# Where a step's maxima are taken in VectorE's order: from the end of the step before to the head of the step that uses them

## The chip, the core and the metric

One Trainium2 chip, one of its cores. The metric is the device time of one execution in microseconds (us), lower is better. The engines are named as in the profile: PE is TensorE's matmuls, PEld its weight loads, DVE is VectorE, ACT ScalarE, POOL GpSimd and SP SyncE, which issues the transfers.

## The reference, cut to what matters

```python
def reference(x, itok_B_0_30, L0_cond_weights, L0_ffn_W_base, L0_ffn_b_base, L0_ffn_W_gate, L0_ffn_A, L0_ffn_B):
    # x is (32, 128, 2048) float32
    w = L0_cond_weights[itok_B_0_30]                     # (32, 128, 128), one matrix for each batch element
    y = jnp.einsum('bct,bcd->bdt', x, w)                 # conditioning
    result = jnp.einsum('bnd,od->bno', y, W_base) + b_base
    probs = softmax(jnp.einsum('bnd,ed->bne', y, W_gate))
    top_p, top_i = top_k(probs, 2)                       # 2 of 8 experts, rank 16 each
    route_w = one-hot sum of the two, weighted by top_p / sum(top_p)
    h = jnp.einsum('bnd,erd->bner', y, A)
    delta = jnp.einsum('bner,eor->bno', h * route_w[..., None], B)
    return x + result + delta * SCALING
```

## The kernel before, in words

The 2048 input features are cut into two halves, k = 0 and k = 1, and the 32 batch elements into 16 pairs. A step n (0 to 31) handles one pair with one half: steps 0 to 15 take k = 0 and write partial sums to a scratch tensor, steps 16 to 31 take k = 1, add the partial sums, route the tokens and add the low-rank delta. Between step 15 and step 16 the weights of the second half are loaded, scaled and transposed (the turn). Every float32 matmul is made of three float16 matmuls on high and low parts (`three`, lines 995 to 997), after scaling by powers of two.

The large product of a step is a Strassen-like scheme: seven products q = 0 to 6 for each half s = 0 and 1 of the output, twelve matmuls of 512 columns each (`product`). Its four results for each s (C11, C12, C21, C22) are finished on VectorE by `finish(n, s, c)`: one instruction that reads a bank of PSUM and a copy (L716) and one that multiplies with the weights' scales (L720, all its operands in SBUF). GpSimd adds each finished tile to the residual (`add_r`, L429), and in steps 0 to 15 also adds the bias to each residual tile ahead of it (`add_bias`, L419).

Every engine works through a list of its own that is written out by hand, in order, and waits on semaphores. What matters here is how the conditioning of the next step is prepared, in this chain:

- `find_maxima(n + 1)` on VectorE: the largest absolute value of each row of x (L659, 128 x 2048) and of the conditioning weights (L661, 128 x 256) of step n + 1, into `amax`. It signals `amax_ready`.
- `transpose_maxima(n + 1)` on TensorE (L1067): one small matmul in its list right behind `product(n, 0, 0)` and `make_features(n)`, ahead of the other products of step n. It waits for `amax_ready` and signals `amax_tr`.
- `find_top(n + 1)` on VectorE, right behind `features(n)` (L728, which needs the matmuls of `make_features(n)` into bank_h); `spread_maxima(n + 1)` on TensorE behind the third product; `scale_x(n + 1)` on VectorE; `split_x_hi` on ScalarE (L466, L467); `split_x_lo` on VectorE (L684, L686).
- `cond(n + 1, ...)` on TensorE, from behind the sixth product of step n on. It waits for the last instruction of `split_x_lo` (tile w_cond_parts, L686).

In steps 16 to 30 VectorE also does the routing (`route_tokens`, `weigh_features`) between `find_top` and the first `finish`, TensorE transposes the weighed features (`transpose_hw`, L1095) behind the fifth product, and ScalarE copies them (L611) ahead of its `split_x_hi`.

In the kernel before, VectorE takes `find_maxima(n + 2)` near the end of step n, between the last `s_lower` and `finish(n, 1, C12)`:

```python
                    s_lower(n + 1, S3)
                if n + 2 < NSTEP:
                    find_maxima(n + 2)
                finish(n, 1, C12)
```

x of step n + 2 has been loaded by then (SyncE issues it early in step n, once `split_x_lo` of step n + 1 has freed the buffer).

Of the kernel before, what the change touches and what calls it, by code (L numbers as in the profile page):

```python
# [13 lines left out]
NSTEP = 2 * NP  # L14
# [38 lines left out]
def adaln_ffn_kernel(nc, x, idx, w_cond, w_base, b_base, w_gate, a_lora, b_lora, out):  # L53
# [4 lines left out]
    with ExitStack() as ctx:  # L58
# [584 lines left out]
        def _(dve):  # L643
            links = [0]

            def link(ins):
                links[0] += 1
                ins.then_inc(dve_chain, 1)
                dve.wait_ge(dve_chain, links[0])
# [5 lines left out]
            def find_maxima(n):  # L655
                if n > 0:
                    dve.wait_ge(amax_tr, n)
                dve.wait_ge(x_in, 16 * (n + 1))
                nc.vector.tensor_reduce(amax[:, 0:2], X[:, :, :], AX_X, ALU.max, apply_absolute_value=True)  # L659
                dve.wait_ge(wc_in, 32 * (n + 1))  # L660
                nc.vector.tensor_reduce(amax[:, 2:4], WC[:, :, :], AX_X, ALU.max,  # L661
                                        apply_absolute_value=True).then_inc(amax_ready, 1)

            def find_top(n):
                dve.wait_ge(amax_tr, n + 1)
                link(nc.vector.tensor_reduce(amax_top[:, :], BC[0:4, 0:P], AX_X, ALU.max))
                power_of_two(top_pow2[:, :], amax_top[:, :], top_clamped[:, :])
                if n > 0:
                    dve.wait_ge(amax_spread, n)
                nc.vector.tensor_scalar(top_diag[:, :], ident[0:4, 0:4], top_pow2[:, :], None,  # L670
                                        ALU.mult).then_inc(amax_top_ready, 1)
# [35 lines left out]
            def finish(n, s, c):  # L707
                m = 8 * n + 4 * s + c
                src, at, q, copy, op = ((BY[0], 0, 2, P1_COPY, ALU.add), (BY[1], 0, 5, U2_COPY, ALU.add),
                                        (BX[s], 2, 6, P4_COPY, ALU.subtract), (BX[s], 1, 6, P5_COPY, ALU.add))[c]  # L710
                _, o = tile_of(m % 8)
                dve.wait_ge(prod_done, n_prod(n, s, q))
                dve.wait_ge(p_copied, n_copy(n, s, copy))
                if m >= 2:
                    dve.wait_ge(r_added, m - 1)
                nc.vector.scalar_tensor_tensor(out=TM[:, m % 2, :], in0=src[:, :],  # L716
                                               scalar=y_inv[:, n % 2, c // 2:c // 2 + 1],
                                               in1=PC[:, at, :], op0=ALU.mult, op1=op).then_inc(t_done, 1)
                dve.wait_ge(t_done, m + 1)
                nc.vector.tensor_tensor(TM[:, m % 2, :], TM[:, m % 2, :], inv_w[:, o:o + Q],  # L720
                                        ALU.mult).then_inc(r_ready, 1)

            def features(n):
                dve.wait_ge(h_done, n + 1)
                if 0 < n <= NP:
                    dve.wait_ge(h_out, 16 * n)
                for i in range(2):
                    ins = nc.vector.scalar_tensor_tensor(out=h[:, i, :], in0=BH[:, i * HW:(i + 1) * HW],  # L728
                                                         scalar=y_inv[:, n % 2, i:i + 1], in1=inv_ag[:, :],
                                                         op0=ALU.mult, op1=ALU.mult)  # L730
                if n < NP:
                    ins.then_inc(h_ready, 1)
                else:
                    link(ins)
                    dve.wait_ge(h_in, 16 * (n - NP + 1))
                    ins = nc.vector.tensor_tensor(h[:, :, :], h[:, :, :], h0[:, :, :], ALU.add)
                    ins.then_inc(h_ready, 1)
                    dve.wait_ge(h_ready, n + 1)
# [31 lines left out]
            def weigh_features(n):  # L770
                if n > NP:
                    dve.wait_ge(hwT_filled, n - NP)
                for i in range(2):
                    ins = nc.vector.tensor_tensor(
                        hw[:, i, :].rearrange("p (e r) -> p e r", e=E),
                        h[:, i, 0:ER].rearrange("p (e r) -> p e r", e=E),
                        route[:, i, :].rearrange("p (e a) -> p e a", a=1).to_broadcast([P, E, R]), ALU.mult)
                link(ins)
                link(nc.vector.tensor_tensor(hw[:, :, :], hw[:, :, :],
                                             inv_b[:, :].rearrange("p (a n) -> p a n", a=1).to_broadcast([P, 2, P]),  # L780
                                             ALU.mult))
                link(nc.vector.tensor_reduce(hw_max[:, :, :], hw[:, :, :], AX_X, ALU.max, apply_absolute_value=True))
                power_of_two(hw_pow2[:, :, :], hw_max[:, :, :], hw_clamped[:, :, :])
                link(nc.vector.reciprocal(hw_rpow2[:, :, :], hw_pow2[:, :, :]))
                if n > NP:
                    dve.wait_ge(d_added, 8 * (n - NP))
                link(nc.vector.tensor_scalar(hw_inv[:, :], hw_pow2[:, :, 0], 1.0 / TOP, None, ALU.mult))
                nc.vector.scalar_tensor_tensor(out=hw[:, :, :], in0=hw[:, :, :], scalar=TOP,
                                               in1=hw_rpow2[:, :, :].to_broadcast([P, 2, P]),
                                               op0=ALU.mult, op1=ALU.mult).then_inc(hw_ready, 1)  # L790

            def split_hwT_lo(n):
                dve.wait_ge(hwT_hi, n - NP + 1)
                nc.vector.scalar_tensor_tensor(out=hwT[:, 1, :], in0=BD[:, 0:2 * P], scalar=1.0, in1=hwT[:, 0, :],
                                               op0=ALU.mult, op1=ALU.subtract).then_inc(hwT_ready, 1)
# [130 lines left out]
            w_sums_and_lower(6)  # L926
            w_sums_and_lower(7)

            find_maxima(1)
            for n in range(NSTEP):  # L930
                more, second = n + 1 < NSTEP, n >= NP
                features(n)
                if more:
                    find_top(n + 1)
                if second:
                    route_tokens(n)
                    weigh_features(n)
                finish(n, 0, C11)
                if more:
                    scale_x(n + 1)  # L940
                if second:
                    split_hwT_lo(n)
                if more:
                    split_x_lo(n + 1, 0)
                    split_x_lo(n + 1, 1)
                finish(n, 0, C12)
                if second:
                    add_delta(n, 0)
                finish(n, 0, C21)
                finish(n, 0, C22)  # L950
                if second:
                    add_delta(n, 1)
                if more:
                    s_lower(n + 1, A11)
                    s_lower(n + 1, S1)
                if second:
                    add_delta(n, 2)
                if more:
                    sum_s2(n + 1)
                    s_lower(n + 1, A12)  # L960
                if second:
                    add_delta(n, 3)
                finish(n, 1, C11)
                if more:
                    s_lower(n + 1, S2)
                if second:
                    add_delta(n, 4)
                if more:
                    sum_s4_s3(n + 1)
                    s_lower(n + 1, A22)  # L970
                if second:
                    add_delta(n, 5)
                if more:
                    s_lower(n + 1, S4)
                    s_lower(n + 1, S3)
                if n + 2 < NSTEP:
                    find_maxima(n + 2)
                finish(n, 1, C12)
                if second:
                    add_delta(n, 6)  # L980
                    add_delta(n, 7)
                finish(n, 1, C21)
                finish(n, 1, C22)
                if n == NP - 1:
                    dve.wait_ge(r_added, 8 * NP)
                    w_scales(NU)
                    for g in range(NU, 2 * NU):
                        if g + 1 < 2 * NU:
                            w_scales(g + 1)
                        w_sums_and_lower(g)  # L990
# [232 lines left out]
```

## Time and profile before

| | |
|---|---|
| time, median of 3 runs | 1655.7 us (1655.53 to 1656.45) |
| profiled execution, its own time | 1655.53 us |
| its span, first to last instruction | 1653.7 us |
| mean granted TensorE clock | 0.973 of full |
| PE busy | 1530.8 us, 93% |
| DVE busy | 1301.4 us, 79% |
| POOL busy | 615.8 us, 37% |
| ACT busy | 595.5 us, 36% |
| chain that ended last | PE 76%, DVE 15%, ACT 4% |

The busy shares are averages over stages that differ. Steps 0 to 15 fill about 119 to 796 us of the span, the turn the stretch up to 869 us, and steps 16 to 31 the rest; what one edit is worth has to be read from the stage in which it lies. In a timeline a row starts with its start and its duration; a wait ahead of it stands in square brackets with what ended it.

### The profile page before, as it was taken

To read this page: it belongs to the slowest core of one execution; us is meant where nothing else is said; L and a number is where in the kernel's file an instruction comes from. 1 tells how busy PE (TensorE), PEld (TensorE's weight loads), DVE (VectorE), ACT (ScalarE), POOL (GpSimd) and SP (SyncE) were. 2 spreads that over 40 slices of the span, in tenths; PEclk is the share of its full clock that TensorE was granted. 3 is DMA by queue.
4 is the path that set the end of the run, shared out by engine and by line. 5 is a ranking of instruction groups with operands and counts; after the bars stand their busy time and mean duration, and the time that the engine had idled before them with its cause. 6 is when DMAs were issued, how large, how long until landed. Compare 5 with 4: busy or idle time off the path is not lost.

```text
span 1653.7 us, 25726 instructions
## 1 busy us (share of the span) xinstructions
PE 1530.8 (93%) x9539; PEld 832.7 (50%) x9539; DVE 1301.4 (79%) x2234; ACT 595.5 (36%) x996; POOL 615.8 (37%) x467
## 2 busy tenths in 40 slices
PE   5359999999999999999659999999999999999998
PEld 4245555555555555555454555545554554554553
DVE  4777888888888888888776888888888888888874
ACT  6563333333333333333583322333332233333231
POOL 2253555555555555555461212212221221221222
PEclk9679999999999999999889999999999999999999
DMA  5243444444444444444622334434324443332432
GB/s 193 87 143 90 134 134 134 135 135 132 134 133 132 128 135 134 135 135 137 212 89 79 93 99 134 133 98 129 111 82 121 134 119 111 122 102 84 135 106 70
DMA packets 102911, 201.87 MB, mean 122 GB/s; under 512 B 10874, under 2 KB 24186, under 8 KB 102266
## 3 DMA queue, kind: packets, MB, share of 16 engines
q1 hardware_dynamic: 102786, 200.22, 39.4%
q8 instruction: 76, 1.25, 0.3%
q14 instruction: 49, 0.40, 0.1%
HBM read 128.96 MB, written 71.22 MB: 121 GB/s over the span
## 4 chain that ended last, share of the span: by engine, by line
PE 76%; DVE 15%; ACT 4%; issue 4%; DMA 1%; POOL 1%; SPq 0%; POOLq 0%; ACTq 0%; DVEq 0%
PE bank_x L995 9%; PE bank_x L996 9%; PE bank_x L997 9%; PE bank_y L997 8%; PE bank_y L996 8%; PE bank_y L995 8%; PE bank_h L997 3%; PE bank_h L995 3%; PE bank_h L996 3%; PE bank_z L997 3%; PE bank_z L995 3%; PE bank_z L996 3%; PE bank_c L995 2%; PE bank_c L996 2%; PE bank_c L997 2%
## 5 line engine op out<-in xcount | busy, mean ns | idle before, releaser
L429 POOL TENSOR_TENSOR x_res<-x_res,t_sums 128x512 f32<-128x512 f32 x256 | 344.7, 1349 | 924.6 <-DVE t_sums L720 769.7
L995 PE MATMUL bank_x<-TT,s_parts 128*128 128x512 f16 x768 | 293.1, 382 | 13.3 <-POOL TT L413 7.5
L996 PE MATMUL bank_x<-TT,s_parts 128*128 128x512 f16 x768 | 292.8, 381 | 0.0
L997 PE MATMUL bank_x<-TT,s_parts 128*128 128x512 f16 x768 | 292.6, 381 | 0.0
L995 PE MATMUL bank_y<-TT,s_parts 128*128 128x512 f16 x768 | 291.1, 379 | 0.0
L996 PE MATMUL bank_y<-TT,s_parts 128*128 128x512 f16 x768 | 291.1, 379 | 0.0
L997 PE MATMUL bank_y<-TT,s_parts 128*128 128x512 f16 x768 | 291.1, 379 | 0.0
L506 ACT ACTIVATE p_copies<-bank_x,y_inv 128x512 f32<-128x512 f32 x128 | 87.4, 683 | 440.5 <-PE bank_x L997 346.6
L491 ACT ACTIVATE s_parts<-a_full 128x512 f16<-128x512 f32 x224 | 141.0, 630 | 270.6 <-DVE a_full L698 123.3
L720 DVE TENSOR_TENSOR t_sums<-t_sums,inv_w 128x512 f32<-128x512 f32 x256 | 218.7, 854 | 8.8
L419 POOL TENSOR_TENSOR x_res<-x_res,BT 128x512 f32<-128x512 f32 x128 | 199.3, 1557 | 1.2
L693 DVE TENSOR_TENSOR s_parts<-a_full,s_parts 128x512 f16<-128x512 f32 x224 | 192.0, 885 | 3.0 <-ACT s_parts L491 3.0
L716 DVE SCALAR_TENSOR_TENSOR t_sums<-bank_y,y_inv,p_copies 128x512 f32<-128x512 f32 x128 | 95.3, 745 | 78.2 <-PE bank_y L997 77.3
L995 PEld LDWEIGHTS bank_x<-TT,s_parts 128*128 128x128 f16 x768 | 75.3, 98 | 96.2 <-issue 15.3
L997 PEld LDWEIGHTS bank_x<-TT,s_parts 128*128 128x128 f16 x768 | 75.5, 98 | 91.8 <-issue 1.9
L997 PEld LDWEIGHTS bank_y<-TT,s_parts 128*128 128x128 f16 x768 | 75.2, 98 | 90.6
L716 DVE SCALAR_TENSOR_TENSOR t_sums<-bank_x,y_inv,p_copies 128x512 f32<-128x512 f32 x128 | 95.2, 744 | 30.7 <-PE bank_x L997 30.7
L996 PEld LDWEIGHTS bank_x<-TT,s_parts 128*128 128x128 f16 x768 | 75.4, 98 | 82.0 <-issue 1.4
L996 PEld LDWEIGHTS bank_y<-TT,s_parts 128*128 128x128 f16 x768 | 75.1, 98 | 81.7
L995 PEld LDWEIGHTS bank_y<-TT,s_parts 128*128 128x128 f16 x768 | 75.2, 98 | 81.2
L995 PE MATMUL bank_c<-w_cond_parts,x_parts 128*128 128x128 f16 x512 | 93.0, 220 | 23.7 <-DVE w_cond_parts L686 15.5
L474 ACT ACTIVATE a_full<-bank_c 128x512 f32<-128x512 f32 x128 | 76.1, 594 | 101.2 <-PE bank_c L997 101.2
(214 smaller groups left out, 2717.6 us busy)
## 6 DMA issues: line engine op xcount, KB each, us to landing
x<-in_x_dram SPq DMA_DIRECT2D x32, 1024.0 KB, 5.5
x_res<-in_x_dram SPq DMA_DIRECT2D x128, 256.0 KB, 3.7
part_scratch<-x_res SPq DMA_DIRECT2D x128, 256.0 KB, 3.0
x_res<-part_scratch SPq DMA_DIRECT2D x128, 256.0 KB, 4.0
out_dram<-x_res SPq DMA_DIRECT2D x128, 256.0 KB, 3.0
x_res<-in_L_ffn_W_base_dram SPq DMA_DIRECT2D x12, 512.0 KB, 4.6
w_cond<-in_L_cond_weights_dram SPq DMA_DIRECT2D x64, 64.0 KB, 3.9
a_full<-in_L_ffn_W_base_dram SPq DMA_DIRECT2D x8, 512.0 KB, 4.7
```

The costliest lines, as they stand in the source:

```text
L419: link(nc.gpsimd.tensor_tensor(XR[:, xr_slot(m), :], XR[:, xr_slot(m), :], bias[:, o:o + Q], ALU.add))
L429: nc.gpsimd.tensor_tensor(XR[:, xr_slot(m), :], XR[:, xr_slot(m), :], TM[:, m % 2, :], ALU.add).then_inc(r_added, 1)
L474: nc.scalar.activation(AF[:, u, :], BC[:, :], ACT.Copy, scale=Y_DOWN).then_inc(af_copied, 1)
L491: nc.scalar.activation(SO[:, slot(n, q), 0, :, :], quads(AF[:, af_of[q], :]), ACT.Copy).then_inc(s_hi, 1)
L506: nc.scalar.activation(PC[:, at, :], src[:, :], ACT.Copy, scale=y_inv[:, par, row:row + 1]).then_inc(p_copied, 1)
L693: nc.vector.tensor_tensor(SO[:, slot(n, q), 1, :, :], quads(AF[:, af_of[q], :]), SO[:, slot(n, q), 0, :, :], ALU.subtract).then_inc(s_lo, 1)
L716: nc.vector.scalar_tensor_tensor(out=TM[:, m % 2, :], in0=src[:, :], scalar=y_inv[:, n % 2, c // 2:c // 2 + 1], in1=PC[:, at, :], op0=ALU. ...
L720: nc.vector.tensor_tensor(TM[:, m % 2, :], TM[:, m % 2, :], inv_w[:, o:o + Q], ALU.mult).then_inc(r_ready, 1)
L995: nc.tensor.matmul(dst, lhs[0], rhs[0], start=start, stop=False, skip_group_check=chained)
L996: nc.tensor.matmul(dst, lhs[0], rhs[1], start=False, stop=False, skip_group_check=chained)
L997: return nc.tensor.matmul(dst, lhs[1], rhs[0], start=False, stop=stop, skip_group_check=chained)
```

## The change

`find_maxima(n + 2)` is taken out of the end of step n on VectorE, `find_maxima(n + 1)` is put at the head of step n, ahead of `features(n)`. The call ahead of the loop goes into the loop as its first call. The number of calls (32), their operands and all other engines' lists are the same.

```diff
@@ -926,9 +926,10 @@
             w_sums_and_lower(6)
             w_sums_and_lower(7)
 
-            find_maxima(1)
             for n in range(NSTEP):
                 more, second = n + 1 < NSTEP, n >= NP
+                if more:
+                    find_maxima(n + 1)
                 features(n)
                 if more:
                     find_top(n + 1)
@@ -973,8 +974,6 @@
                 if more:
                     s_lower(n + 1, S4)
                     s_lower(n + 1, S3)
-                if n + 2 < NSTEP:
-                    find_maxima(n + 2)
                 finish(n, 1, C12)
                 if second:
                     add_delta(n, 6)
```

## Rows read from the trace of the kernel before

**Rows 1.** Busy time by stretch (length, PE, PEld, DVE, ACT, POOL, granted clock, DMA share, GB/s).
```profile
338.00:760.00 422.00, 422.00 (x2666) 221.09 (x2665) 340.43 (x434) 143.77 (x230) 233.10 (x162) 1.00 0.43 132
1200.00:1600.00 400.00, 391.68 (x2385) 201.32 (x2384) 336.30 (x662) 123.11 (x204) 86.56 (x66) 1.00 0.38 111
```

**Rows 2.** Waits (us, times, longest): TensorE's; VectorE's of 130 to 760 us.
```profile
PE bank_c L995 <- DVE w_cond_parts L686: 15.5, 15, 1.2
...
DVE h L728 <- PE bank_h L997: 15.2, 15, 1.0
```

**Rows 3.** Timeline of TensorE around the head of a step below 16.
```profile
371.70 0.38 PE L997 MATMUL bank_y<-TT,s_parts 128*128 128x512 f16 x1
...
374.29 0.38 PE L997 MATMUL bank_x<-TT,s_parts 128*128 128x512 f16 x1
...
379.88 0.22 PE L997 MATMUL bank_h<-FT,s_parts 128*128 128x136 f16 x1
379.94 0.27 PE L1067 MATMUL bank_c<-ident,amax 128*4 128x128 f32 x1
```

**Rows 4.** Timeline of VectorE over the same stretch.
```profile
371.50 2.27 DVE L659 TENSOR_REDUCE amax<-x 128x2 f32<-128x2048 f32 x1
373.69 0.40 DVE L661 TENSOR_REDUCE amax<-w_cond 128x2 f32<-128x256 f32 x1
...
374.79 0.69 DVE L720 TENSOR_TENSOR t_sums<-t_sums,inv_w 128x512 f32<-128x512 f32 x1
375.40 0.74 DVE L716 SCALAR_TENSOR_TENSOR t_sums<-bank_x,y_inv,p_copies 128x512 f32<-128x512 f32 x1
376.18 1.26 DVE L720 TENSOR_TENSOR t_sums<-t_sums,inv_w 128x512 f32<-128x512 f32 x1
...
378.14 0.99 DVE L720 TENSOR_TENSOR t_sums<-t_sums,inv_w 128x512 f32<-128x512 f32 x1
380.14 0.63 DVE L728 SCALAR_TENSOR_TENSOR h<-bank_h,y_inv,inv_ag 128x136 f32<-128x136 f32 x2 [1.01 <-PE bank_h L997]
```

**Rows 5.** Timeline of GpSimd over the same stretch.
```profile
375.62 1.27 POOL L429 TENSOR_TENSOR x_res<-x_res,t_sums 128x512 f32<-128x512 f32 x1 [6.40 <-DVE t_sums L720]
376.85 1.72 POOL L419 TENSOR_TENSOR x_res<-x_res,BT 128x512 f32<-128x512 f32 x1
```

**Rows 6.** Timeline of TensorE around the head of step 23.
```profile
1211.42 0.38 PE L997 MATMUL bank_x<-TT,s_parts 128*128 128x512 f16 x1
...
1217.07 0.27 PE L1067 MATMUL bank_c<-ident,amax 128*4 128x128 f32 x1
...
1231.74 0.23 PE L995 MATMUL bank_c<-w_cond_parts,x_parts 128*128 128x128 f16 x1 [1.02 <-DVE w_cond_parts L686]
```

**Rows 7.** Timeline of VectorE over the same stretch.
```profile
1212.76 0.74 DVE L716 SCALAR_TENSOR_TENSOR t_sums<-bank_x,y_inv,p_copies 128x512 f32<-128x512 f32 x1
...
1214.92 1.27 DVE L720 TENSOR_TENSOR t_sums<-t_sums,inv_w 128x512 f32<-128x512 f32 x1
1217.27 0.63 DVE L728 SCALAR_TENSOR_TENSOR h<-bank_h,y_inv,inv_ag 128x136 f32<-128x136 f32 x2 [1.08 <-PE bank_h L997]
...
1230.13 1.28 DVE L684 SCALAR_TENSOR_TENSOR x_parts<-x,xw_scale,x_parts 128x1024 f16<-128x1024 f32 x1 [0.39 <-ACT w_cond_parts L467]
```

**Rows 8.** Timeline of ScalarE in step 23.
```profile
1228.17 0.38 ACT L611 ACTIVATE hwT<-bank_d 128x256 f16<-128x256 f32 x1 [0.93 <-PE bank_d L1095]
1228.66 1.15 ACT L466 ACTIVATE x_parts<-x,xw_scale 128x1024 f16<-128x1024 f32 x1
```

**Rows 9.** Timelines of VectorE and GpSimd at both ends of the turn.
```profile
792.50 2.27 DVE L659 TENSOR_REDUCE amax<-x 128x2 f32<-128x2048 f32 x1
...
799.65 2.81 POOL L429 TENSOR_TENSOR x_res<-x_res,t_sums 128x512 f32<-128x512 f32 x2
...
802.49 0.17 DVE L652 TENSOR_SCALAR row_clamped<-row_sum 128x2 f32<-128x2 f32 x1 [2.38 <-POOL x_res L429]
...
876.40 0.63 DVE L728 SCALAR_TENSOR_TENSOR h<-bank_h,y_inv,inv_ag 128x136 f32<-128x136 f32 x2 [9.10 <-PE bank_h L997]
```

## The prediction

> **What bounds the kernel now.** I read the busy time by stretch first, then the waits of TensorE and VectorE, then the timelines around one head of a step in each half. In steps 0 to 15 TensorE is busy in 422.00 of 422.00 us at a clock of 1.00 [rows 1]: it never waits, so every wait that is new there is paid in full. In steps 16 to 31 it idles about 1 us a step, 15 times, 15.5 us in all, and always for the same thing: the first matmul of the next step's conditioning waits for VectorE's w_cond_parts [rows 2]. VectorE has time to spare on average, but it works in bursts. At a head it idles some 1 us until the matmuls of `make_features` end, 15.2 us over 15 heads (n = 1 to 15) [rows 2] and 1.08 us at head 23 [rows 7], which stands for the 14 heads n = 17 to 30. The reader should see that this 1 us is all the room there is at the new place, while `find_maxima` takes 2.59 us: 371.50 to 373.69 + 0.40 = 374.09 [rows 4].
>
> **What the change removes and adds.** No instruction is added or lost; 30 calls change place, those for the heads n = 1 to 30. The call for n = 0 stays where it was, ahead of `features(0)`, and costs nothing. Queued behind it on VectorE at the new place are `features(n)` and `find_top(n + 1)`; on TensorE `transpose_maxima(n + 1)` waits for it, and all products of step n but the first stand behind that.
>
> *Heads 1 to 15: what is gained at the old place.* The product that C12 needs ends at 371.70 + 0.38 = 372.08 [rows 3]; VectorE comes to C12 only behind the maxima, at about 374.0 [rows 4]. It will now come at 372.12 (VectorE starts 0.04 us behind TensorE: the matmuls into bank_h end at 379.88 + 0.22 = 380.10, L728 starts at 380.14 [rows 3, 4]; I take 0.04 for a signal the other way too). But the product for C21 and C22 ends at 374.29 + 0.38 = 374.67 [rows 3], so C21 cannot start before 374.71, only 0.69 us sooner than the 375.40 of now [rows 4]. Of 2.6 us taken away, 0.7 us at most reaches the end of the step; the rest becomes a wait for TensorE.
>
> *What lies between C21 and the new place.* L720 takes 0.69 us alone (at 374.79), but when GpSimd is in the middle of an instruction it ends 0.55 us behind GpSimd's end: the one at 376.18 ends at 377.44, GpSimd's add at 375.62 + 1.27 = 376.89; the one at 378.14 ends at 379.13, GpSimd's bias add at 376.85 + 1.72 = 378.57 [rows 4, 5]. GpSimd starts an add 0.14 us behind the L720 that feeds it (375.48 to 375.62), and the bias add follows 1.23 us behind that start [rows 5]. With these I run the new order by hand. L720 follows its L716 by 0.78 us, and the next instruction is issued 0.08 us ahead of the end.
> C12: L716 at 372.12, L720 372.90 to 373.59. GpSimd: add 373.73 to 375.00, bias add 374.96 to 376.23.
> C21: L716 at 374.71, L720 issued at 375.49, blocked by the bias add, ends 376.78. GpSimd: add 376.92 to 378.19.
> C22: L716 at 376.70, L720 issued at 377.48, blocked by that add, ends 378.74.
> Maxima: 378.66 to 381.25. The transpose starts at 381.29, where it now starts at 379.94 [rows 3].
> The wait is **1.35 us a head, 15 heads: 20.3 us**, in full, as TensorE has no slack there. Later waits of the step do not grow, since VectorE is only 1.03 us late at L728 (381.17 against 380.14).
>
> Bounds of this term: if the bias add does not get in C21's way, C22 ends 0.61 us sooner and the wait is 0.74 us (11.1 us). Below that, with no blocking at all, the four instructions take 2.78 us from 374.71 to 377.49 and the maxima are ready at 380.08: 0.18 us a head, 2.7 us.
>
> The Trainium skill, page "SBUF — State Buffer", section "Who interferes with whom", says that a VectorE instruction with two SBUF inputs and a GpSimd instruction that reads SBUF shut each other out for a whole instruction; the rows agree (1.26 against 0.69 us). The same section says that `tensor_reduce` never contends on this chip. By that the moved maxima keep their 2.59 us wherever they fall and nothing is to be added to the sum; by the opposite rule the time would be that of the third rival.
>
> *Heads 17 to 30.* There are no bias adds here. The product for C21 ends at 1211.42 + 0.38 = 1211.80 [rows 6]. C21 starts now at 1212.76 [rows 7] behind the maxima, C12 and two delta adds; without the maxima these are through some 2.5 us sooner, so C21 will start at 1211.84. From C21's start to C22's end took 1214.92 + 1.27 - 1212.76 = 3.43 us [rows 7], with C22's L720 behind GpSimd's add, as it will be again. So C22 ends at 1215.27, the maxima run from 1215.19 to 1217.78, and the transpose starts at 1217.82, not 1217.07 [rows 6]: TensorE waits 0.75 us. That is not yet the cost, because TensorE waits for VectorE again at 1231.74 [rows 6]; the cost is how late w_cond_parts is. L728 is late by 1217.70 - 1217.27 = 0.43 us [rows 7]. But one link of the chain hangs on TensorE: ScalarE copies hwT at 1228.17, as soon as TensorE has transposed it, and starts L466 at 1228.66 [rows 8]; VectorE's L684 waits for ScalarE there [rows 7]. With TensorE 0.75 us late the copy runs from 1228.92 to 1229.30 and L466 starts at about 1229.24, 0.58 us late. So **0.58 us a head, 14 heads: 8.1 us**; the bounds are 0.43 (6.0 us) and 0.75 (10.5 us).
>
> *Head 16 and the turn.* At 876.40 VectorE has idled 9.10 us [rows 9], so the maxima cost nothing there; with a cover below 2.6 us they would. At the start of the turn VectorE waits for GpSimd's last add, which ends at 799.65 + 2.81 = 802.46 [rows 9]. Ten steps lie between the maxima at 371.50 [rows 4] and those at 792.50 [rows 9]: 421.00 us, 42.10 a step. In the new order the last add comes 0.14 us behind C22, 378.88 to 380.15; 421.00 us later that is 801.15. **1.3 us gained**, between 0 (the weights' transfers set the turn) and 2.6 (all of the maxima).
>
> Sum: 20.3 + 8.1 - 1.3 = 27.1 us on the profiled execution's own 1655.53, so 1682.6 us, 1683. The median of the runs, 1655.7, lies 0.2 us above that execution. What a measurement of this kernel can tell from no change is 0.2%, 3.3 us.
>
> **The rivals.**
> 1. *No bias add in the way of C21*: 11.1 + 8.1 - 1.3 = 17.9, 1673 us. For it: the bias add starts only 0.53 us ahead of L720. Against it: GpSimd is idle before, and nothing else holds its add back.
> 2. *Nothing blocks and the maxima just fit*: 2.7 - 1.3 = 1.4, 1657 us, no change. For it: TensorE asks for the maxima 5.27 us after the product that C21 needs (374.67, 379.94), and 2.78 + 2.59 is 5.37. Against it: the blocked L720s of now.
> 3. *The reduce and GpSimd shut each other out*: GpSimd's last add, due at 378.88, would wait for L659 and then hold up L661 by some 1.3 us. Over 29 heads that adds 38 us: 1721 us. Against it: none of the rows shows a reduce drawn out; none shows one beside an add either.
> 4. *The clock falls in the new waits*: a product of twelve matmuls takes 374.29 - 371.70 = 2.59 us [rows 3], and at 1.2 instead of 2.4 GHz as much again; over 29 heads 75 us, 1758 us. Against it: with waits of 1.02 us in each step the clock stays at 1.00 [rows 1, 6].
> 5. *Faster*: TensorE's wait for w_cond_parts goes, because VectorE comes to `features` with less behind it. 1.02 x 14 + 1.3 = 15.6 us gained, 1640 us. It decides only if L728 can start before 1216.2; against it, L728 waits for its matmuls until 1217.23 now [rows 7], and they do not move forward.
>
> **How the numbers follow.** The forecast has a chance of 0.70 and a range of its own of 1679 us (20.3 + 6.0 - 2.6) to 1686 us (20.3 + 10.5 - 0). Rival 1 has 0.10, rival 2 0.07, rival 3 0.05, rival 4 0.03, rival 5 0.05. The range of 1670 to 1688 takes in the forecast and rival 1 (down to 11.1 + 6.0 - 2.6 = 14.5 us) and leaves 0.20 outside. Faster 0.05, within 0.2% 0.07, slower 0.88.
>
> **What would show it.** In the profile after: L1067 with a new wait for VectorE's amax, 1.35 us in 15 heads and 0.75 us in 14; a step below 16 of 43.45 us instead of 42.10, a step above 16 longer by 0.58 us; TensorE's wait for w_cond_parts down from 1.02 to some 0.85 us; VectorE's idle time ahead of L728 gone; L659 still at 2.27 us; C21's L720 at 1.3 us below step 16. I am wrong if VectorE still idles ahead of `features`, if TensorE has no new wait, or if L659 is drawn out.

## The result, and the profile after

The changed kernel takes 1682.74 us (median of 4, 1681.62 to 1683.14), the kernel before beside it 1655.62 us: a ratio of 1.0162, 95% interval 1.0144 to 1.0179. It is slower by 27.1 us. The line numbers of the profile after are one lower from TensorE's part of the kernel on (L1066 is the transpose, L994 to L996 the matmuls); those of VectorE's helpers are as before.

The first view is the busy time of the two stretches of [rows 1], with the same columns:

```profile
338.00:760.00 422.00, 409.82 (x2602) 214.87 (x2601) 334.00 (x419) 139.34 (x223) 218.90 (x157) 1.00 0.42 130
1200.00:1600.00 400.00, 387.82 (x2362) 198.89 (x2361) 332.85 (x659) 123.95 (x207) 85.50 (x65) 1.00 0.37 111
```

TensorE, which filled the first stretch, now misses 12 us of it, and the clock is still 1.00. Who it waited for stands in its waits over the whole execution (us in total, times, longest):

```profile
PE bank_c L1066 <- DVE amax L661: 27.0, 29, 1.2
PE bank_c L994 <- DVE w_cond_parts L686: 12.2, 15, 1.0
```

The first row is new, 29 waits for the 29 heads in question; the second stood at 15.5 us in [rows 2]. The timelines of a head below 16 answer to [rows 3 to 5]. VectorE:

```profile
377.38 0.75 DVE L716 SCALAR_TENSOR_TENSOR t_sums<-bank_y,y_inv,p_copies 128x512 f32<-128x512 f32 x1 [0.54 <-PE bank_y L996]
378.16 0.69 DVE L720 TENSOR_TENSOR t_sums<-t_sums,inv_w 128x512 f32<-128x512 f32 x1
379.97 0.75 DVE L716 SCALAR_TENSOR_TENSOR t_sums<-bank_x,y_inv,p_copies 128x512 f32<-128x512 f32 x1 [1.11 <-PE bank_x L996]
380.75 1.28 DVE L720 TENSOR_TENSOR t_sums<-t_sums,inv_w 128x512 f32<-128x512 f32 x1
381.96 0.74 DVE L716 SCALAR_TENSOR_TENSOR t_sums<-bank_x,y_inv,p_copies 128x512 f32<-128x512 f32 x1
382.73 1.26 DVE L720 TENSOR_TENSOR t_sums<-t_sums,inv_w 128x512 f32<-128x512 f32 x1
383.91 2.27 DVE L659 TENSOR_REDUCE amax<-x 128x2 f32<-128x2048 f32 x1
386.11 0.40 DVE L661 TENSOR_REDUCE amax<-w_cond 128x2 f32<-128x256 f32 x1
386.44 0.61 DVE L728 SCALAR_TENSOR_TENSOR h<-bank_h,y_inv,inv_ag 128x136 f32<-128x136 f32 x2
```

GpSimd:

```profile
379.00 1.26 POOL L429 TENSOR_TENSOR x_res<-x_res,t_sums 128x512 f32<-128x512 f32 x1 [4.52 <-DVE t_sums L720]
380.22 1.26 POOL L419 TENSOR_TENSOR x_res<-x_res,BT 128x512 f32<-128x512 f32 x1
382.18 1.26 POOL L429 TENSOR_TENSOR x_res<-x_res,t_sums 128x512 f32<-128x512 f32 x1 [0.69 <-DVE t_sums L720]
384.07 1.27 POOL L429 TENSOR_TENSOR x_res<-x_res,t_sums 128x512 f32<-128x512 f32 x1 [0.63 <-DVE t_sums L720]
```

TensorE's transpose:

```profile
386.57 0.27 PE L1066 MATMUL bank_c<-ident,amax 128*4 128x128 f32 x1 [1.21 <-DVE amax L661]
```

The reader should see three things. VectorE now stands idle where the maxima were: 0.54 us ahead of C12 and 1.11 us ahead of C21, for products that had been finished by the time it came in [rows 4]. The idle time ahead of L728 is gone. C21's L720 at 380.75 is drawn out to 1.28 us, because GpSimd's bias add of 380.22 is under way (experiment 1 shows that it is the cause). And L659 keeps its 2.27 us although a GpSimd add (384.07) lies wholly inside it.

The same in a head above 16, which answers to [rows 6 to 8]. VectorE, TensorE, ScalarE:

```profile
1234.67 0.75 DVE L716 SCALAR_TENSOR_TENSOR t_sums<-bank_x,y_inv,p_copies 128x512 f32<-128x512 f32 x1 [1.09 <-PE bank_x L996]
...
1238.03 2.27 DVE L659 TENSOR_REDUCE amax<-x 128x2 f32<-128x2048 f32 x1
...
1240.55 0.61 DVE L728 SCALAR_TENSOR_TENSOR h<-bank_h,y_inv,inv_ag 128x136 f32<-128x136 f32 x2
...
1253.52 1.28 DVE L684 SCALAR_TENSOR_TENSOR x_parts<-x,xw_scale,x_parts 128x1024 f16<-128x1024 f32 x1 [0.52 <-ACT w_cond_parts L467]
```

```profile
1240.68 0.27 PE L1066 MATMUL bank_c<-ident,amax 128*4 128x128 f32 x1 [0.62 <-DVE amax L661]
...
1255.13 0.23 PE L994 MATMUL bank_c<-w_cond_parts,x_parts 128*128 128x128 f16 x1 [0.80 <-DVE w_cond_parts L686]
```

```profile
1251.78 0.38 ACT L611 ACTIVATE hwT<-bank_d 128x256 f16<-128x256 f32 x1 [1.28 <-PE bank_d L1094]
1252.06 1.14 ACT L466 ACTIVATE x_parts<-x,xw_scale 128x1024 f16<-128x1024 f32 x1
```

The starts of L728 (one for each step) divide the span of the profiled execution into pieces that add up to it. In brackets stands the distance between two starts, where most agree:

| piece, us | before | after | difference |
|---|---|---|---|
| up to L728 of step 0 | 127.54 | 125.89 | -1.65 |
| L728 of step 0 to that of 15 (a step) | 631.50 (42.10) | 651.88 (43.48, the first 43.15) | +20.38 |
| the turn, L728 of 15 to that of 16 | 117.36 | 118.13 | +0.77 |
| L728 of step 16 to that of 31 (a step) | 730.57 (48.69, the last 48.86) | 738.27 (49.25, the first 49.14, the last 48.85) | +7.70 |
| from L728 of step 31 to the end | 46.73 | 46.73 | 0.00 |

### The profile page after: what moved, and what is told of

It reads as the page before. It is cut to its first block, busy times and chain, and to the rows that moved or that the text cites. A ratio compares the mean times of both kernels' runs of the same rounds, so it can differ in the third digit from the quotient of the medians.

```text
span 1680.9 us, 25726 instructions
## 1 busy us (share of the span) xinstructions
PE 1536.2 (91%) x9539; PEld 833.5 (50%) x9539; DVE 1310.5 (78%) x2234; ACT 593.9 (35%) x996; POOL 603.9 (36%) x467
## 3 DMA queue, kind: packets, MB, share of 16 engines
q8 instruction: 76, 1.25, 0.3%
## 4 chain that ended last, share of the span: by engine, by line
PE 75%; DVE 13%; issue 6%; ACT 4%; DMA 1%; POOL 0%; SPq 0%; POOLq 0%; DVEq 0%; ACTq 0%
PE bank_y L995 9%; PE bank_y L996 9%; PE bank_y L994 9%; PE bank_x L994 9%; PE bank_x L996 8%; PE bank_x L995 8%; DVE amax L659 4%; PE bank_z L996 3%; PE bank_z L995 3%; PE bank_z L994 3%; DVE t_sums L716 3%; PE bank_c L994 2%; PE bank_c L995 2%; PE bank_c L996 2%; ACT TT L516 1%
## 5 line engine op out<-in xcount | busy, mean ns | idle before, releaser
L429 POOL TENSOR_TENSOR x_res<-x_res,t_sums 128x512 f32<-128x512 f32 x256 | 340.2, 1329 | 963.0 <-DVE t_sums L720 809.3
L994 PE MATMUL bank_x<-TT,s_parts 128*128 128x512 f16 x768 | 292.9, 381 | 13.4 <-POOL TT L413 7.4
L996 PE MATMUL bank_x<-TT,s_parts 128*128 128x512 f16 x768 | 292.6, 381 | 0.0
L996 PE MATMUL bank_y<-TT,s_parts 128*128 128x512 f16 x768 | 291.1, 379 | 0.0
L994 PE MATMUL bank_y<-TT,s_parts 128*128 128x512 f16 x768 | 291.0, 379 | 0.0
L720 DVE TENSOR_TENSOR t_sums<-t_sums,inv_w 128x512 f32<-128x512 f32 x256 | 223.3, 872 | 8.8
L419 POOL TENSOR_TENSOR x_res<-x_res,BT 128x512 f32<-128x512 f32 x128 | 191.9, 1499 | 1.3
L716 DVE SCALAR_TENSOR_TENSOR t_sums<-bank_y,y_inv,p_copies 128x512 f32<-128x512 f32 x128 | 95.8, 748 | 95.4 <-PE bank_y L996 94.4
L716 DVE SCALAR_TENSOR_TENSOR t_sums<-bank_x,y_inv,p_copies 128x512 f32<-128x512 f32 x128 | 95.5, 746 | 63.7 <-PE bank_x L996 63.7
L994 PEld LDWEIGHTS bank_x<-TT,s_parts 128*128 128x128 f16 x768 | 75.4, 98 | 96.2 <-issue 15.1
L996 PEld LDWEIGHTS bank_x<-TT,s_parts 128*128 128x128 f16 x768 | 75.5, 98 | 91.6 <-issue 1.8
L996 PEld LDWEIGHTS bank_y<-TT,s_parts 128*128 128x128 f16 x768 | 75.1, 98 | 90.6
L994 PEld LDWEIGHTS bank_y<-TT,s_parts 128*128 128x128 f16 x768 | 75.1, 98 | 81.2
L994 PE MATMUL bank_c<-w_cond_parts,x_parts 128*128 128x128 f16 x512 | 93.0, 220 | 20.4 <-DVE w_cond_parts L686 12.2
```

The lines of the kernel that those rows point to most:

```text
L419: link(nc.gpsimd.tensor_tensor(XR[:, xr_slot(m), :], XR[:, xr_slot(m), :], bias[:, o:o + Q], ALU.add))
L429: nc.gpsimd.tensor_tensor(XR[:, xr_slot(m), :], XR[:, xr_slot(m), :], TM[:, m % 2, :], ALU.add).then_inc(r_added, 1)
L994: nc.tensor.matmul(dst, lhs[0], rhs[0], start=start, stop=False, skip_group_check=chained)
L996: return nc.tensor.matmul(dst, lhs[1], rhs[0], start=False, stop=stop, skip_group_check=chained)
```

## The experiments

All ratios are to the kernel before, run beside them. "A step" is the distance between two starts of L728 (or its successor in the line count).

**1. The bias add out of C21's way.** GpSimd's list in the changed kernel:

```diff
                     for j in range(8):
-                        if j < 7:
+                        if j < 6:
                             add_bias(8 * n + j + 1)
+                        if j == 5:
+                            add_bias(8 * n + 7)
                         add_r(8 * n + j)
```

> The changed kernel, but GpSimd takes the bias add of each step's last tile ahead of the add for C12, where it idles now, instead of behind it. My theory: that bias add holds up C21's L720 by 0.61 us in heads 1 to 15, so without it C22 and the maxima end 0.61 us sooner. TensorE's wait for the maxima falls from 1.38 to some 0.77 us, the step below 16 from 43.48 to 42.87 us, the whole by 9 us to 1673.5 us; steps above 16 stay at 49.25 us. Rival: the maxima are late for another reason (the GpSimd add that follows C21, or the reduce beside GpSimd), then the step stays at 43.48 us and the time at 1683 us.

Measured: 1674.34 us, ratio 1.0109 (1.0092 to 1.0125); the step below 16 takes 42.82 us, the one above 16 49.25. VectorE at a head of this kernel (L718 is the former L716, L722 the former L720, L661 the former L659):

```profile
377.90 0.75 DVE L718 SCALAR_TENSOR_TENSOR t_sums<-bank_x,y_inv,p_copies 128x512 f32<-128x512 f32 x1 [0.67 <-PE bank_x L998]
378.68 0.69 DVE L722 TENSOR_TENSOR t_sums<-t_sums,inv_w 128x512 f32<-128x512 f32 x1
379.29 0.75 DVE L718 SCALAR_TENSOR_TENSOR t_sums<-bank_x,y_inv,p_copies 128x512 f32<-128x512 f32 x1
380.07 1.20 DVE L722 TENSOR_TENSOR t_sums<-t_sums,inv_w 128x512 f32<-128x512 f32 x1
381.20 2.27 DVE L661 TENSOR_REDUCE amax<-x 128x2 f32<-128x2048 f32 x1
```

C21's second instruction is back at 0.69 us, and from C21's start to the maxima's it takes 3.30 us instead of 3.94. Of the 1.38 us that a head below 16 costs, 0.66 came from where that one GpSimd instruction stood.

**2. Only the small reduce at the head.** The kernel before, with `find_maxima` cut in two; the large reduce stays at the end of the step before:

```diff
-            find_maxima(1)
+            find_x_maxima(1)
             for n in range(NSTEP):
                 more, second = n + 1 < NSTEP, n >= NP
+                if more:
+                    find_w_maxima(n + 1)
                 features(n)
...
                 if n + 2 < NSTEP:
-                    find_maxima(n + 2)
+                    find_x_maxima(n + 2)
```

> The kernel before, with only the small reduce over the conditioning weights (L661, 0.40 us) moved to the head; the large one (2.27 us) stays at the end of the step before. My theory: the head has about 1 us of room, so 0.40 us there is free: 1655.6 us, steps of 42.10 and 48.69 us, no wait of TensorE for amax. Rival: whatever stands at the head costs in proportion (0.40 of 2.67 us, of the 27 us lost): 1659.7 us.

Measured: 1655.21 us (median of 10), ratio 0.9997 (0.9987 to 1.0006); steps of 42.10 and 48.69 us. VectorE at a head (L667 the small reduce, L734 the former L728):

```profile
377.01 0.41 DVE L667 TENSOR_REDUCE amax<-w_cond 128x2 f32<-128x256 f32 x1
378.41 0.63 DVE L734 SCALAR_TENSOR_TENSOR h<-bank_h,y_inv,inv_ag 128x136 f32<-128x136 f32 x2 [0.99 <-PE bank_h L1005]
```

The place is not dear as such: 0.41 us, which fits into the 1 us that VectorE idled there, is free.

**3. TensorE asks later.** The changed kernel, TensorE's list:

```diff
                 make_features(n)
-                if more:
+                if more and second:
                     transpose_maxima(n + 1)
                 for q in range(1, NPROD):
                     product(n, 0, q)
+                    if q == 1 and more and not second:
+                        transpose_maxima(n + 1)
```

> The changed kernel, but in steps 0 to 15 TensorE's transpose of the maxima stands one product (2.6 us) later in its list, behind the second product instead of ahead of it; steps 16 to 31 as they are. My theory: TensorE loses its time only by standing in front of the transpose; with 2.6 us more to do first it finds the maxima ready, and VectorE has 3.9 us of idle time behind find_top, so nothing else comes late. Step below 16 back to 42.10 us, the whole near 1682.7 - 20.7 = 1662 us, the step above 16 still 49.25 us. Rival: what costs is VectorE being late itself (at features, or by more blocking with GpSimd); then moving the transpose changes little and the time stays within a few us of 1683.

Measured: 1661.65 us, ratio 1.0034 (1.002 to 1.0048). Steps below 16 are back at 42.10 us (but for the first, 43.16, in which L728 comes late once), those above 16 stay at 49.25. VectorE of this kernel:

```profile
377.81 2.27 DVE L659 TENSOR_REDUCE amax<-x 128x2 f32<-128x2048 f32 x1
380.01 0.40 DVE L661 TENSOR_REDUCE amax<-w_cond 128x2 f32<-128x256 f32 x1
380.34 0.61 DVE L728 SCALAR_TENSOR_TENSOR h<-bank_h,y_inv,inv_ag 128x136 f32<-128x136 f32 x2
381.98 0.28 DVE L666 TENSOR_REDUCE amax_top<-bank_c 4x1 f32<-4x128 f32 x1 [1.03 <-PE bank_c L1066]
```

VectorE is as burdened as in the changed kernel: no idle time ahead of L728. Yet TensorE loses nothing there. VectorE's lateness by itself is harmless in these steps; their 20 us were lost because the one small matmul that needs the maxima stood in TensorE's list ahead of work that was ready.

**4. The chain above 16 shortened.** The kernel before (maxima at the old place); VectorE's and ScalarE's lists in steps 16 to 30. `finish` calls its new argument between L716 and L720; `find_scales` is L675 to L677, `add_x` L678 and L679. Steps 0 to 15 keep VectorE's old order (the `else` for them is left out below).

```diff
-                finish(n, 0, C11)
-                if more:
-                    scale_x(n + 1)
-                if second:
-                    split_hwT_lo(n)
-                if more:
-                    split_x_lo(n + 1, 0)
-                    split_x_lo(n + 1, 1)
+                if more and second:
+                    finish(n, 0, C11, lambda: find_scales(n + 1))
+                    add_x(n + 1)
+                    split_x_lo(n + 1, 0)
+                    split_hwT_lo(n)
+                    split_x_lo(n + 1, 1)
...
+                if more:
+                    split_x_hi(n + 1, 0)
                 if n >= NP:
                     act.wait_ge(hwT_filled, n - NP + 1)
                     nc.scalar.activation(hwT[:, 0, :], BD[:, 0:2 * P], ACT.Copy).then_inc(hwT_hi, 1)
                 if more:
-                    split_x_hi(n + 1, 0)
                     split_x_hi(n + 1, 1)
```

> The kernel before (maxima at the old place), with the chain to w_cond_parts shortened in steps 16 to 30: VectorE computes the scales (L675 to L677) between the two instructions of the first finish, ahead of the GpSimd add that blocks L677 (1.11 us where it takes about 0.15 alone), ScalarE takes its first high part ahead of the copy of hwT, and VectorE the first low part ahead of the low part of hwT. My theory of steps above 16: only this chain makes TensorE wait, 1.02 us a step; it gets about 1.5 us shorter, the wait goes, step 47.67 us instead of 48.69, the whole 1655.6 - 15.3 = 1640 us. Rival: TensorE then waits for something else of VectorE's (the first finish comes 0.5 us later, hwT some 1 us later) and the time stays at 1655 us.

Measured: 1643.36 us, ratio 0.9924 (0.9907 to 0.9941); the step above 16 takes 47.87 us, not 47.67, and TensorE keeps a wait of 0.21 us. VectorE in the kernel before:

```profile
1227.50 1.12 DVE L677 TENSOR_SCALAR xw_scale<-rpow 128x4 f32<-128x4 f32 x1
...
1229.14 0.15 DVE L679 SCALAR_TENSOR_TENSOR y_inv<-pow 128x2 f32<-128x2 f32 x1
```

and in this one (L682 and L686 are the former L677 and L679):

```profile
1221.47 0.17 DVE L682 TENSOR_SCALAR xw_scale<-rpow 128x4 f32<-128x4 f32 x1
...
1222.75 1.23 DVE L686 SCALAR_TENSOR_TENSOR y_inv<-pow 128x2 f32<-128x2 f32 x1
```

The scales no longer wait for GpSimd, 0.17 us; GpSimd's add (1222.38 to 1223.96) now falls on y_inv, which had taken 0.15 us in these steps.

**5. Both together: maxima at the head, chain shortened.** The changed kernel with the diff of experiment 4.

> The changed kernel (maxima at the head) with the shortened chain to w_cond_parts of steps 16 to 30. My theory: there TensorE's wait of 0.76 us for the maxima was partly paid out of the wait of 1.02 us for w_cond_parts; with that wait gone the 0.76 us is paid in full, so a step above 16 takes 47.67 + 0.76 = 48.43 us (49.25 in the changed kernel), the step below 16 stays at 43.48, and the whole is 1682.7 - 1.0 - 14 x 0.82 = 1670 us. Rival: the lateness of VectorE is what costs in these steps, 0.43 to 0.58 us each as before, and the step takes 48.1 to 48.25 us: 1666 to 1668 us.

Measured: 1668.92 us, ratio 1.0081 (1.0064 to 1.0098); steps of 43.48 and 48.30 us. Of TensorE's 15 waits for w_cond_parts one of 0.2 us is left, and those for the maxima are as they were:

```profile
PE bank_c L1081 <- DVE amax L662: 26.9, 29, 1.2
```

48.30 lies between the two expectations. Experiment 9 settles it: TensorE's own step is 47.50 us, not 47.67, and 48.30 is 0.80 more. That is TensorE's late start at the transpose in full: it starts at 1232.60 where its place was 1231.81, 0.06 us behind the start of the last matmul of bank_h. In the changed kernel the same late start (1240.68 for 1239.90, 0.78 us) adds only 0.56 to the step, the rest being paid out of the other wait: the first matmul of the conditioning is 0.96 us late there (1255.13 for 1254.17), 1.18 in the kernel before. 47.50 + 0.78 + 0.96 makes the 49.25, and 47.50 + 1.18 the 48.69.

**6. One more reduce at the head.** The changed kernel; the extra result is used for nothing:

```diff
                 nc.vector.tensor_reduce(amax[:, 0:2], X[:, :, :], AX_X, ALU.max, apply_absolute_value=True)
+                if n > 1:
+                    link(nc.vector.tensor_reduce(row_sum[:, 0, :], X[:, :, 0:KH // 2], AX_X, ALU.max,
+                                                 apply_absolute_value=True))
```

> The changed kernel with one more reduce of 128 x 1024 behind the large one at each head, its result used for nothing: some 1.15 us more at the head (half of 2.27). My theory: at the head there is no room left in either kind of step, so it is paid in full: TensorE's wait for amax 2.5 and 1.9 us, steps of 44.6 and 50.4 us, 29 x 1.15 = 33 us more, 1716 us. Rival: part of it is absorbed above 16 by TensorE's wait for w_cond_parts, then 1700 to 1708 us.

Measured: 1725.57 us, ratio 1.0416 (1.0398 to 1.0433), almost 10 us more than I expected. The profiled execution took 1726.90 us. Above 16 a step takes 50.50 us, 1.25 more than in the changed kernel. Below 16 most take 44.73 us, again 1.25 more, but four of fifteen take 46.41. TensorE's waits, and then the busy time by stretch around a head of the common kind and one of the four (columns as in [rows 1]):

```profile
PE bank_c L1068 <- DVE amax L663: 63.3, 29, 2.5
```

```profile
214.00:218.00 4.00, 1.78 (x31) 1.60 (x28) 3.97 (x4) 0.00 (x0) 3.43 (x3) 1.00 0.63 201
218.00:224.00 6.00, 5.75 (x28) 2.60 (x29) 1.67 (x8) 0.69 (x1) 0.33 (x1) 1.00 0.17 47
258.00:263.00 5.00, 2.54 (x44) 2.35 (x41) 4.97 (x5) 0.40 (x1) 4.29 (x4) 1.00 0.57 193
263.00:268.00 5.00, 5.00 (x16) 1.98 (x17) 1.14 (x6) 0.56 (x1) 0.06 (x1) 0.66 0.10 36
```

Behind a wait of 2.5 us TensorE goes on at a granted clock of 0.66 in 263 to 268 us, that is partly at 1.2 GHz, while behind an equal wait at 218 us it keeps 2.4 GHz. The step loses 1.68 us more by it. 29 x 1.25 + 4 x 1.68 = 43 us, and 1682.7 + 43 = 1725.7, against 1726.9 for the execution in which the four were counted; how many there were in the others (1722.9 to 1726.9) is not known. Both parts are needed, and my fourth rival, which the change itself did not meet, exists one size up. What sets the four heads apart from the other eleven stays open. Above 16, with waits of 1.9 us, no step lost more than the 1.25.

**7. ScalarE's order alone.** The changed kernel with only the order of hwT's copy changed as in experiment 4 (ScalarE's part of that diff, and `split_x_lo(n + 1, 0)` ahead of `split_hwT_lo(n)`).

> The changed kernel with only the order of hwT's copy changed: in steps 16 to 30 ScalarE takes its first high part ahead of the copy of hwT, VectorE the first low part ahead of hwT's. My theory: of the 0.56 us that a step above 16 has grown, 0.43 is VectorE's lateness at features and the rest comes through the copy of hwT, which TensorE's wait makes late; without that link the step takes 49.25 - 0.15 = 49.10 us, the whole 2 us less. Rival: ScalarE has nothing to do with it and the step stays at 49.25 us.

Measured, one execution: 1681.28 us; the step above 16 takes 49.19 or 49.20 us in most steps. By this one execution the link exists but gives 0.06 us a step, not 0.15.

**8. y_inv early too.** Experiment 4's kernel, with `find_scales(n + 1)` and the instruction for y_inv both between L716 and L720.

> The kernel before with the shortened chain, and y_inv (L679 in the kernel before) also computed between the two instructions of the first finish. With the scales alone moved, that instruction, with both inputs in SBUF, fell beside GpSimd's add and took 1.23 instead of 0.15 us, and TensorE's wait for w_cond_parts kept 0.21 us. My theory: with y_inv ahead of that add nothing in the chain is blocked, the wait goes, and the step above 16 falls from 47.87 to the 47.51 us that TensorE's own work takes (48.69 less the 1.18 us by which the first matmul of the conditioning starts later than its place); 15 x 0.36 = 5.4 us less than 1643.4: 1638 us. Rival: the 0.36 us is TensorE's or ScalarE's own, and the time stays at 1643 us.

Measured: 1642.43 us, ratio 0.9922 (0.9909 to 0.9936); a step of 47.81 us. The step is 0.06 us shorter than in experiment 4, where I expected 0.36. VectorE (L694 is the former L684):

```profile
1221.92 1.94 DVE L694 SCALAR_TENSOR_TENSOR x_parts<-x,xw_scale,x_parts 128x1024 f16<-128x1024 f32 x1 [0.27 <-ACT w_cond_parts L467]
```

The add has moved on to the next instruction with two inputs in SBUF: 1.94 us where it takes 1.28.

**9. The add behind the chain.** Experiment 8's kernel:

```diff
-                    finish(n, 0, C11, lambda: (find_scales(n + 1), find_y_scales(n + 1)))
-                    add_x(n + 1)
-                    split_x_lo(n + 1, 0)
+                    finish(n, 0, C11, lambda: (find_scales(n + 1), find_y_scales(n + 1), add_x(n + 1),
+                                               split_x_lo(n + 1, 0)))
```

> The kernel with all scales early, and the second instruction of the first finish (which lets GpSimd's add start) now also behind the sum in x and the first low part. With y_inv out of the way that add only fell on the next instruction with two SBUF inputs (x_parts 1.94 instead of 1.28 us), and TensorE's first conditioning matmul still came 0.30 us late (1224.18 for 1223.88). My theory: the add costs the chain whatever it falls beside, so it has to start behind the chain; then the first low part takes 1.28 us again, the step above 16 takes 47.51 us instead of 47.81, 15 x 0.30 = 4.5 us less than 1642.4: 1638 us. Rival: the add now falls beside later instructions and they hold TensorE up as much, or the 0.30 us is not VectorE's: 1642 us.

Measured: 1638.12 us, ratio 0.989 (0.9873 to 0.9906); every step above 16 takes 47.50 us. VectorE, the low parts of the first and of the second half:

```profile
1221.17 1.29 DVE L694 SCALAR_TENSOR_TENSOR x_parts<-x,xw_scale,x_parts 128x1024 f16<-128x1024 f32 x1 [0.87 <-ACT w_cond_parts L467]
...
1223.57 2.23 DVE L694 SCALAR_TENSOR_TENSOR x_parts<-x,xw_scale,x_parts 128x1024 f16<-128x1024 f32 x1
```

The add still costs an instruction of VectorE's 0.95 us, but the second low part, for which nobody waits. TensorE never waits for w_cond_parts, and this kernel takes 1.1% less time than the kernel before. In experiment 4 the add fell on y_inv, in experiment 8 on the first low part; only here, with the add behind the chain, does the conditioning start in its place.

## Why the prediction held, and where it did not

*The wait in heads 1 to 15, 1.35 us each, paid in full.* Shown. The steps grew by 1.38 us, 20.7 us for 20.3, and each row of the hand-made timeline came out: with C12's start laid over the real one (372.12 and 377.38, an offset of 5.26), C21 is at 379.97 for 379.97 forecast, C22's L720 ends at 383.99 for 384.00, the transpose starts at 386.57 for 386.55. Experiment 3 shows that these steps lose nothing once the transpose stands later in TensorE's list, experiment 2 that work which fits into the idle time ahead of L728 costs nothing.

*The bias add in C21's way.* Shown by experiment 1, 0.66 us a head for my 0.61; rival 1 falls.

*The rivals 2 to 5.* Rival 2 falls by the wait itself. Rival 3 falls by L659 at 2.27 us with a whole add inside it; all 32 of them in the changed kernel take 2.27 to 2.29 us. The Trainium skill, page "SBUF — State Buffer", section "Who interferes with whom", says that `tensor_reduce` never contends with GpSimd on this chip. The row agrees. Rival 4 did not occur here (1.00 in both stretches), but did in experiment 6. Rival 5: the wait for w_cond_parts is not to be had by unburdening VectorE at the end of the step; it is to be had, as experiments 4, 8 and 9 show, by shortening the chain behind L728.

*Heads 17 to 30, 0.58 us each.* The size held, 0.56 a step and 7.7 us for 8.1 in all. Its split did not quite: by the rows after, L728 is 0.45 us late (its matmuls would have let it start at 1240.10, it starts at 1240.55), and from L728 to TensorE's matmul it takes 14.58 us for 14.47 before, 0.11 where I had 0.15. Experiment 7 takes only 0.06 of it away. Experiment 5 confirms the step that TensorE's wait at the head is no cost of its own as long as the second wait stands behind it.

*The turn, 1.3 us gained.* In the profiled execution this term missed by some 1.7 us: the turn is 0.77 us longer. Of that 0.33 us is head 15's own wait: TensorE's 1.38 us fall behind L728 of step 15, which was itself 1.05 us late. What kept the total on the forecast is luck: 1.65 us less ahead of step 0, where the change does nothing. That piece ran from 125.81 to 127.64 us over the profiled executions of the eleven kernels.

From head 15's transpose to the first matmul of the first product behind the turn the changed kernel takes 109.70 us (777.90 to 887.60), the kernel before 110.32 (758.83 to 869.15): 0.62 us gained. The start of the chain is as forecast, GpSimd's last add ends 1.4 us sooner behind that transpose and VectorE starts behind it (42.26 us after the transpose, 43.66 in the kernel before). But the last tile of the weights' first load lands later, ScalarE waits 1.18 us for it at 821.24. From that first matmul to L728 of step 16 it then takes 8.30 us for 7.25, because the product runs at the lower clock for longer. The next two rows are the busy time of the stretch that this product fills, first before, then after (columns as in [rows 1]):

```profile
869.15:873.50 4.35, 4.35 (x15) 1.67 (x16) 0.00 (x0) 0.00 (x0) 0.00 (x0) 0.62 0.00 0
```

```profile
887.60:893.00 5.40, 5.40 (x15) 2.10 (x16) 0.67 (x2) 0.03 (x1) 0.00 (x0) 0.50 0.00 0
```

Neither piece is settled by one execution. Up to the product, experiments 2, 4, 8 and 9, with x's maxima at the old place, take 110.0 to 111.2 us, experiments 5, 6 and 7, with them at the head, 108.5 to 109.9, but experiment 1, at the head too, 111.8. Behind it, executions of either order take from 7.0 to some 8.3 us. So the 1.3 us is not shown, and not refuted on average either; the forecast's total owes this step nothing.

*A term of mine that was mis-sized, found by the experiments.* In rival 5, and again ahead of experiment 4, I took the idle time ahead of a matmul (1.02 us in [rows 6]) for what the wait costs. The matmul's place was 1230.56 (0.22 behind its forerunner's start at 1230.34), it started at 1231.74: 1.18 us, because the idle time only counts from the end of the last matmul in flight. That is why the bound of TensorE's own step is 47.50 us and not 47.67, and why the wait forecast as 1.35 us reads 1.21 in the row while the step grew by 1.38, and the one forecast as 0.75 us reads 0.62 while the transpose came 0.78 late. TensorE's wait for w_cond_parts reads 0.80 for my 0.85.

## What to carry to other kernels

In hand-ordered lists, ask of each moved instruction not how long it is but who asks for its result, how far down in that engine's list the request stands, and what ready work is queued behind it. Here 2.6 us of work moved to the head of a step cost 1.38 us a step against an engine that was full, and nothing once the request stood one product later. And where an instruction of one engine draws out one of another, as GpSimd's add did with VectorE's in experiments 4 and 8, moving the victim only changes the victim: start the other engine's instruction behind the chain that matters.

## What the runs showed of the hardware

- A GpSimd add (1.26 to 1.58 us) held up whichever VectorE instruction with two SBUF inputs started while it was under way, whatever its size: 128 x 2 in 1.23 for 0.15 us, 128 x 512 in 1.28 for 0.69, 128 x 1024 in 1.94 and 2.23 for 1.28; and also the 128 x 4 tensor_scalar with one, 1.12 for 0.17. A reduce of 128 x 2048 beside it kept its 2.27 us, and L716, which reads one of its two inputs from PSUM, its 0.75 us (0.74 to 0.75 in all 110 places of the kernel before where an add ran beside it).
- The clock's answer to a short wait is not the same each time: with some 2.5 us of TensorE waiting once a step, 4 of 15 steps lost another 1.68 us at the lower clock (experiment 6), and with 1.2 us none did (the changed kernel).
- The idle time shown ahead of a matmul is less than what the wait costs: rows of 1.02, 0.62 and 1.21 us stood for late starts of 1.18, 0.78 and 1.38 us.
